# Weighted sums of attention one batch later, with six probability tiles

**Profiler page.** One profiled execution on the slowest core, in us unless ns is written; L12 is line 12 of the kernel. 1 busy time (PEld: TensorE's weight loads), 2 busy tenths in 40 slices (PEclk: granted clock), 3 DMA queues, 4 the chain that ended last, 5 costly groups with the idle time before them and its releaser, 6 DMA issues.

```text
span 1378.5 us, 31439 instructions; the slowest of 8 cores (1370.9 to 1378.5 us)
## 1 busy us (share of the span) xinstructions
PE 1244.4 (90%) x12672; PEld 712.3 (52%) x12672; DVE 493.4 (36%) x1045; ACT 731.6 (53%) x842; POOL 169.3 (12%) x127
## 2 busy tenths in 40 slices
PE   2889989999899998999977677899899989998997
PEld 1565756657566585666743333344344434443443
DVE  5865353442524325333312665112211221122113
ACT  4758878788687887888896444111211121112111
POOL 2034131230312205000000332000000000000000
PEclk9999999999999999999999999999999999999999
DMA  8778455190642708000002336552244134313411
GB/s 264 229 209 249 129 153 171 41 273 12 192 132 80 244 3 258 20 2 2 2 2 92 92 92 204 177 153 66 87 153 153 46 116 152 129 46 126 151 45 61
DMA packets 52237, 165.84 MB, mean 120 GB/s; under 512 B 5760, under 2 KB 6016, under 8 KB 52096
## 3 DMA queue, kind: packets, MB, share of 16 engines
q1 hardware_dynamic: 52096, 163.83, 38.3%
HBM read 136.55 MB, written 27.26 MB: 119 GB/s over the span
## 4 chain that ended last, share of the span: by engine, by line
PE 75%; ACT 7%; DVE 6%; issue 5%; DMA 3%; POOL 2%; SPq 1%; DVEq 0%; ACTq 0%; POOLq 0%
PE psA L562 23%; PE psB L584 12%; PE psB L421 11%; PE psA L463 10%; PE psB L411 9%; PE psB L494 8%; ACT pt L628 4%; POOL x L376 2%; DVE pt L770 2%; DMA gu<-gub 1%; DVE bst_sb L818 1%; DMA xt<-x 1%; ACT ybuf L646 1%; PE psB L509 1%; PE psA L391 1%
## 5 line engine op out<-in xcount | busy, mean ns | idle before, releaser
L628 ACT ACTIVATE pt<-psA 128x1024 bf16<-128x1024 f32 x576 | 527.4, 981 | 112.5 <-PE psA L463 109.1
L562 PE MATMUL psA<-x2t,gu 128*128 128x512 bf16 x1536 | 341.6, 386 | 21.1 <-DVE hT L862 13.7
L562 PEld LDWEIGHTS psA<-x2t,gu 128*128 128x128 bf16 x1536 | 152.0, 99 | 209.2 <-issue 34.4
L463 PE MATMUL psA<-qt,kt 64*128 64x256 bf16 (+1 forms) x2304 | 189.9, 268 | 20.3 <-ACT pt L628 15.7
L421 PE MATMUL psB<-xatt,wsl 128*128 128x512 bf16 x768 | 199.6, 391 | 2.8 <-DVE kt L723 2.3
L494 PEld LDWEIGHTS psB<-vg,pt 128*128 128x128 bf16 x4352 | 171.4, 98 | 51.8 <-issue 18.2
L494 PE MATMUL psB<-vg,pt 128*128 128x65 bf16 x4352 | 188.5, 194 | 9.2 <-DVE pt L770 9.2
L677 ACT ACTIVATE sil<-psA 128x512 bf16<-128x512 f32 x96 | 56.9, 597 | 261.4 <-PE psA L562 261.3
L862 DVE TENSOR_TENSOR hT<-sil,psA 128x512 bf16<-128x512 bf16 x96 | 65.7, 687 | 287.3 <-ACT sil L677 287.2
L584 PE MATMUL psB<-wd,hT 128*128 128x512 bf16 x768 | 166.4, 379 | 0.0
L411 PE MATMUL psB<-wsl,xatt 128*128 128x128 bf16 x2048 | 133.6, 219 | 0.2
(11 more groups left out here) (55 smaller groups left out, 560.9 us busy)
## 6 DMA issues: line engine op xcount, KB each, us to landing
gu<-gub SPq DMA_DIRECT2D x96, 512.0 KB, 3.6
xt<-x SPq DMA_DIRECT2D x32, 512.0 KB, 6.5
stage<-wqkv SPq DMA_DIRECT2D x24, 512.0 KB, 6.2
stage<-wgate SPq DMA_DIRECT2D x24, 512.0 KB, 5.9
stage<-wup SPq DMA_DIRECT2D x24, 512.0 KB, 5.8
gub<-wbf SPq DMA_DIRECT2D x48, 256.0 KB, 4.6
stage<-wdown SPq DMA_DIRECT2D x24, 512.0 KB, 5.7
xres<-x SPq DMA_DIRECT2D x16, 512.0 KB, 3.4
```

What stands on the lines that cost most here:

```text
L463: m = t.matmul(psA[:, 2 * k + h, kk * nq:kk * nq + nq], kt[pr, g % 2, kb * 128:(kb + 1) * 128], qt[pr, g % 2, q0:q0 + nq], start=True, sto ...
L562: m = t.matmul(psA[:, 2 * (n % 2) + w, :], gu[:, n % 4, w, dc, :], x2t[:, dc, c * 512:(c + 1) * 512], start=(dc == 0), stop=(dc == DC - 1))
L628: a.activation(out=dst, in_=src, func=AF.Exp, scale=0.125)._wait_ge(qk_ok, tile + 1).then_inc(exp_ok, 1)
```

**Starting point.**

| | before |
|---|---|
| time, median of 3 | 1379.13 us (1379.03 to 1380.68) |
| profiled execution, its own time | 1380.09 us |
| its span on the slowest core | 1378.5 us |
| TensorE busy | 1244.4 us (90%) |
| ScalarE busy | 731.6 us (53%) |
| VectorE busy | 493.4 us (36%) |
| granted TensorE clock, the 8 cores | 0.974 to 0.978 |

**Computes.**

```python
x = tokens                                  # (4, 4096, 1024)
# attention of one sequence, 16 heads of 64
h = rmsnorm(layernorm(x)) * norm_w
q, k, v = h @ Wq, *split(h @ Wkv)
sim = einsum('bhid,bhjd->bhij', q, k) * 64 ** -0.5
attn = softmax(where(causal_mask, -max, sim))
o = sigmoid(h @ Wg) * einsum('bhij,bhjd->bhid', attn, v)
x = x + layernorm(o @ Wout)
# feed-forward, hidden 3072, int weights / 127
h = layernorm(x)
x = x + layernorm((silu(h @ Wg'.T) * (h @ Wu'.T)) @ Wd'.T)
```

**Patch.** TensorE does the weighted sums of batch b - 1, not of b, after the scores of b + 1 and the pieces of b. The transposes of a block, its normalisation and its copy move one batch later too. The masks stay where they are in VectorE's program. There are six probability tiles, and ScalarE waits for the weighted sums of the tile six before.

```diff
-        pt = sb(att, "pt", [128, 4, 1024], BF16)
+        pt = sb(att, "pt", [128, 6, 1024], BF16)
...
             scores(0)
-            for b in range(NBATCH + 2):
+            for b in range(NBATCH + 3):
                 if b + 1 < NBATCH:
                     scores(b + 1)
-                if slot_of(b - 2):
-                    to_cols(*slot_of(b - 2))
+                if slot_of(b - 3):
+                    to_cols(*slot_of(b - 3))
                 if b < NBATCH:
                     for piece in pieces_of(b):
                         project(*piece)
-                if b < NBATCH:
-                    weighted(b)
+                if 1 <= b <= NBATCH:
+                    weighted(b - 1)
...
-                if tile >= 4:
-                    a.wait_ge(pv_ok, tile - 3)
+                if tile >= 6:
+                    a.wait_ge(pv_ok, tile - 5)
...
-            for b in range(NBATCH + 2):
+            for b in range(NBATCH + 3):
                 if b < NBATCH and slot_of(b):
                     apply_masks(b)
-                if slot_of(b - 1):
-                    g, j = slot_of(b - 1)
+                if slot_of(b - 2):
+                    g, j = slot_of(b - 2)
                     slot = NSB * g + j
-                    v.wait_ge(pv_ok, 2 * b)
+                    v.wait_ge(pv_ok, 2 * (b - 1))
...
-                if slot_of(b - 2):
-                    g, j = slot_of(b - 2)
+                if slot_of(b - 3):
+                    g, j = slot_of(b - 3)
                     v.wait_ge(t2_ok, NSB * g + j + 1)
```

More of the change, by code:

```diff
@@ L494, in weighted @@
                                 m = t.matmul(o_block(slot)[:, s, h, :],
-                                             pt[:, tile % 4, c0:c0 + 128],
+                                             pt[:, tile % 6, c0:c0 + 128],
                                              vg[:, g % 2, kb, 65 * h:65 * h + 65],
@@ L621, in act_program @@
                 k = tile % 2
-                if tile >= 4:
-                    a.wait_ge(pv_ok, tile - 3)
+                if tile >= 6:
+                    a.wait_ge(pv_ok, tile - 5)
                 src = psA[:, 2 * k:2 * k + 2, :]
-                dst = pt[:, tile % 4, :].rearrange("p (h q) -> p h q", h=2)
+                dst = pt[:, tile % 6, :].rearrange("p (h q) -> p h q", h=2)
                 if i == 2 * j + 1:
@@ L760, in apply_masks @@
                     tile = 2 * b + k
-                    p2 = pt[:, tile % 4, :].rearrange("p (h q) -> p h q", h=2)
+                    p2 = pt[:, tile % 6, :].rearrange("p (h q) -> p h q", h=2)
                     m = masks[:, k, :]
```

**After the run.** The kernel now needs 1.5% less time.

| | before | after |
|---|---|---|
| time, median | 1379.29 us (1379.03 to 1380.68) | 1359.66 us |
| ratio to before | | 0.9848, 95% interval 0.9829 to 0.9867 |
| profiled execution, its own time | 1380.09 us | 1359.35 us |
| its span on the slowest core | 1378.5 us | 1357.8 us |
| granted TensorE clock, the 8 cores | 0.974 to 0.978 | 0.981 to 0.986 |

The medians are over all runs and the ratios over those of the faster of two states; in the slower one the cores of one die show a lower granted clock, and one run of the changed kernel took 1485.96 us in it.

What follows compares the result with a forecast made beforehand. TensorE and ScalarE were taken to pace each other in the attention stage. The shift of short sums at its lower end, 1.7 us, with the start of the stage gave about 2.3 us in all: 1376.8 us, range 1372.5 to 1380.0.

Steps and rivals of the forecast that it cites:

- the 9.2 us: Attention stage, whole run: weighted sums' wait for masks, mostly in the last head group; perhaps 1 us on the path.
- A larger term: Group starts: masks ahead of other batches' normalisation and evacuation, pieces wait; 8 groups at some 0.4 us, 1382 us; slower 0.09.
- The two more tiles: Attention stage: extra probability tiles only keep the distance between a tile's reading and rewriting; no gain counted.
- The shift of short sums: 56 block ends, seven groups with pieces: short sums fall after a full pair; 1.7 to 3.4 us, lower end taken.

**Why the prediction was wrong.**

- **The main cause.** The attention stage has eight head groups, here numbered from 0. The kernel lost 5 us at the start of each of groups 1 to 5 (83.7 us against 78.6 us in group 6, which has no weight work), because GpSimd's multiplication of later weights (5.96 us) was released just as VectorE masked the first tiles. Two masks took 3.64 us in place of 0.75, and a small multiplication of the normalisation 1.57 in place of 0.16. With GpSimd's weight work held back until nine of the group's 20 projection pieces were done, with what follows it in GpSimd's program, and no other edit, the kernel of before took 1353.02 us, ratio 0.9806, or 27 us less. The change does not remove the collision: it moves the weighted sums and the normalisation out of its way, and a group takes 79.9 us. Five groups at 3.85 us are 19.2 of the 20 us.
- **The failed step.** The forecast put most of the 9.2 us in which the sums wait for masks into the last group, where ScalarE is saturated, and so off the path; it left about 1 us. The waits of the kernel before say otherwise. From 180 to 600 us, in the groups with projection pieces (us in total, times, longest us):

```profile
PE psB L509 <- DVE on L791: 8.4, 5, 1.7
PE psB L494 <- DVE pt L770: 7.5, 7, 1.4
```

  Five starts of groups at 1.42 us are 7.1 of these 7.5 us. In those groups ScalarE is not saturated and feels them: in the trace of before it idles 6.2 us at the start of group 2. From 600 us to the end of attention there is little:

```profile
PE psB L494 <- DVE pt L770: 0.9, 2, 0.6
```

- **A larger term had the wrong sign.** That VectorE's order changes at a group's start was named as a risk and priced at a loss of 0.4 us in each of 8 groups. The place was right. But before the change the evacuation of the next key piece (VectorE's copy of it out of PSUM) already stood behind the normalisation that GpSimd stretched; the change put it in front. With only normalisation, transposes and copy a batch later, and the sums in place, the kernel took 1365.69 us, and a group 80.87 us: a gain of 2.85 of the 3.85 us a group, about three quarters. With transposes and copy alone later it took 1378.91 us, no gain: the wait of 1.69 us at the transposes came back as 2.17 us at the next key piece. The rest, 1 us a group, came when the sums moved too.
- **The cost of a wait was taken as its own length.** Even the 9.2 us in full would have given half of the gain. A group's start also held 1.69 us at the transposes, behind a VectorE queue that GpSimd stretched, and the fall of TensorE's clock. Of groups 1 to 5 of the kernel before, on 8 cores, those with one stretch at 1.2 GHz (31 of 40) last 83.6 us in the mean, those with one twice as long (7) 84.7, and those with none (only 2) 82.3. With six tiles and nothing else changed the same three means are 83.7 (30), 84.7 (5) and 82.3 (5). So one stretch goes with 1.3 to 1.4 us more, and one twice as long with 2.4 us. After the change none of the 40 groups has one, though a wait of 1.41 us is left in each.
- **The two more tiles** were rightly taken as neutral: alone they gave 1378.24 us, ratio 0.9998.
- **The shift of short sums** was forecast at 1.7 us for 56 block ends, 0.03 us each. Group 6, which has no stall, falls from 78.58 to 78.33 us with 8 block ends, also 0.03 us each. With the stall removed from both kernels, the later sums bring 2.5 us by the medians (1353.02 against 1350.48 us), which is not clear of the noise. So the size of this term fits, and it is a small part of the 20 us; that it arises in the way forecast is not shown.

**What to carry to other kernels.**

Place each row of waits in time before calling it off the path, and look at the boundaries of a loop and not only at its body: 78.6 us for the group without weight work against 83.7 us for the five before it stood in the trace of before. Where a small VectorE instruction takes many times its usual time, look at what GpSimd does in that moment, and release GpSimd's bulk work where VectorE has only PSUM evacuations: one changed wait was worth 27 us here, more than the reordered pipeline. When a wait is taken away and the time stays, as with the transposes, follow the queue of the engine that was waited for.

**What the runs showed of the hardware.**

- VectorE's multiplications with both inputs in SBUF are held up by GpSimd's: in the trace of before one mask took up to 2.11 us against 0.42 us in the median, and the multiplication of 4 numbers a partition 1.58 us against 0.16. Its casts from PSUM beside the same GpSimd work kept their 0.68 to 0.70 us. The Trainium skill, "SBUF — State Buffer", section "SBUF: two separate sides", says that a VectorE instruction with two SBUF inputs and a GpSimd instruction that reads SBUF exclude each other on a shared pair of ports, for the whole instruction. The trace agrees: the stretched 1.57 us began at 270.93 us and ended at 272.50, with GpSimd's work that began at 266.52 and ended at 272.48. GpSimd loses time too: its three multiplications take 5.96 us there and 5.61 us where they were held back.
- TensorE's clock went to 1.2 GHz after two short waits close together (1.42 and 1.69 us, with 0.7 us of work between them), in 38 of the 40 groups that have both. With 1.42 us and then 0.72 us behind 1.7 us of work (normalisation, transposes and copy later, the sums in place), or with a single wait of 1.41 us (the changed kernel), it did so in none of 40 each. The Trainium skill, "TensorE: Matmul & The Clock Gate", section "What's actually happening", says that how busy the array has lately been sets its clock; the runs with and without the second wait agree.
